# A two-layer graph network on one core: two messages and one pair's key rows moved in the fused edge stage

## The edit

Messages 2 and 3 of a block move from the even visit after it to the odd visit after that, behind the second product (`feed`) of the next block; messages 0 and 1 move from the block's own odd visit to the even visit after it. For that the messages 0, 2 and 3 get other banks (`bank_m`). The exponentials of the next visit's first two pairs are issued by ScalarE ahead of the gelus. VectorE's `scale_of` goes to the next even visit, `prepare` and `normalize` one pair later, `statistics` to the odd visit's last pair. In every odd visit the key rows of the second pair are not made by one-hot products but gathered by GpSimd from a new fp32 key table `kf_tab`, which the first stage stores, one store more per block. GpSimd's residual additions move into the middle of a visit's gathers.

```diff
@@ first stage, sync engine
                     sp.dma_start(qv_tab[b * P:(b + 1) * P, :], qvst[:, j, :, :].rearrange("p c d -> p (c d)")).then_inc(stored[j], 16)
+                    sp.wait_ge(qkv_taken, 2 * b + 2)
+                    sp.dma_start(kf_tab[b * P:(b + 1) * P, :], kf[:, b % NK, :]).then_inc(stored[j], 16)
@@ first stage, vector engine
                     if b >= NK:
+                        dve.wait_ge(stored[(b - NK) % NST], 48 * ((b - NK) // NST) + 48)
@@ fused stage, helpers
+            def bank_m(m, c):
+                if m < LASTM:
+                    return bank_y(m) if c == 0 else bank_x(m)
+                return (bank_y(m), bank_x(m))[c % 2]
+            def gathered(v, j):
+                return v % 2 == 1 and j == 1
+            def keys_before(v):
+                return sum(not gathered(a, j) for a in range(v) for j in range(PAIRS))
+            def keys_upto(v, j):
+                return keys_before(v) + sum(not gathered(v, i) for i in range(j + 1))
@@ fused stage, gpsimd
+                        if t % 2 and gathered(v, t // 2):
+                            gather_keys(v, t // 2)
+                        if t == 3 and v >= 1 and out_of(v - 1) is not None:
+                            residual(out_of(v - 1))
+                        if t == 5 and before(v):
+                            shift_result(before(v) - 1)
+                def gather_keys(v, j):
+                    if v >= 2:
+                        pool.wait_ge(k_used, PAIRS * (v - 2) + j + 1)
+                    for t in (2 * j, 2 * j + 1):
+                        pool.indirect_dma_start(
+                            out=kg[:, t % 2, :], out_offset=None, in_=kf_tab,
+                            in_offset=bass.IndirectOffsetOnAxis(ap=dsti[:, v * T + t:v * T + t + 1], axis=0)
+                        ).then_inc(kg_in, 16)
@@ fused stage, scalar engine
-                    weights(v, 0)
+                    if v % 2:
+                        weights(v, 2)
+                        weights(v, 3)
+                        if out:
+                            keep_messages(out - 1, 2)
+                        indicators(v + 1)
+                        weights(v + 1, 0)
+                        if out is not None:
+                            relu(out)
+                        if out:
+                            keep_messages(out - 1, 3)
+                        take(v)
+                        if out is not None:
+                            h1_features(out)
+                        weights(v + 1, 1)
+                        continue
                     if old is not None:
                         keep_messages(old, 0)
...
+                        keep_h1(old)
+                    weights(v, 2)
                     if old is not None:
                         keep_messages(old, 1)
...
                     if hid is not None:
                         y_features(hid)
+                    weights(v, 3)
                     if v + 1 < G:
                         indicators(v + 1)
+                        weights(v + 1, 0)
+                    take(v)
+                    if v + 1 < G:
+                        weights(v + 1, 1)
                     if hid is not None:
                         gelu(hid, 0)
                         gelu(hid, 1)
@@ fused stage, tensor engine: keys
+                    if gathered(v, j):
+                        return
...
+                    last_user = PAIRS * v + j - 2
+                    if last_user >= 0 and gathered(last_user // PAIRS, last_user % PAIRS):
+                        last_user -= 2
@@ fused stage, tensor engine: the order in a visit
+                    if v % 2:
+                        add_up(v, 0)
+                        add_up(v, 1)
+                        if out is not None:
+                            feed(out)
+                        keys(v + 1, 0)
+                        if out:
+                            message(out - 1, 2)
+                        turn(v + 1)
+                        add_up(v, 2)
+                        keys(v + 1, 1)
+                        if out:
+                            message(out - 1, 3)
+                        add_up(v, 3)
+                        carry(v)
+                        if out is not None:
+                            turn_h1(out)
+                        continue
                     keys(v, 2)
+                    add_up(v, 0)
                     if old is not None:
-                        message(old, 2)
-                    add_up(v, 0)
+                        message(old, 0)
                     keys(v, 3)
+                    add_up(v, 1)
                     if old is not None:
-                        message(old, 3)
-                    add_up(v, 1)
+                        message(old, 1)
                     if v + 1 < G:
                         keys(v + 1, 0)
+                        turn(v + 1)
                     if hid is not None:
                         turn_y(hid)
                     add_up(v, 2)
                     if hid is not None:
                         hidden(hid, 0)
+                    add_up(v, 3)
+                    carry(v)
+                    if v + 1 < G:
+                        keys(v + 1, 2)
+                        keys(v + 1, 3)
+                    if hid is not None:
                         hidden(hid, 1)
@@ fused stage, vector engine
+                def key_rows(v, j):
+                    bank = 2 * (j % 2)
+                    return kg if gathered(v, j) else ps[:, bank:bank + 2, 0:KW]
...
-                        elif v >= 1:
+                        elif v >= 1 and v % 2:
                             weigh(v - 1, 3)
-                        shift(j, own.n)
+                        shift(v, j, own.n)
                         if j == 1 and v + 1 < G:
                             to_window(v + 1)
-                        if hid is not None and j == 0:
+                        if before(v) is not None and j == 0:
+                            scale_of(before(v))
+                        if hid is not None and j == 1:
                             prepare(hid)
-                        if hid is not None and j == 1:
+                        if hid is not None and j == 2:
                             normalize(hid)
-                        if out is not None and j == 1:
-                            statistics(out)
-                        if out is not None and j == 2:
-                            scale_of(out)
+                        if v % 2 and j == 3:
+                            if out is not None:
+                                statistics(out)
+                            weigh(v, 3)
```

More of the change, by code:

```diff
@@ L77, in program @@
     qv_tab = nc.dram_tensor("qv_tab", (NP, 2 * D), FP32).ap()
+    kf_tab = nc.dram_tensor("kf_tab", (NP, KW), FP32).ap()
     k_tab = nc.dram_tensor("k_tab", (NPAD, 3 * KW), BF16).ap()
@@ L179, in program @@
             kst = cut([NST, 3, KW], BF16)
-            kf = cut([NK, D])
+            kf = cut([NK, KW])
             r1 = cut([NR, D])
@@ L254, in edge_piece @@
                                  a[lo * GE:hi * GE].rearrange("(g p t) -> p g t", p=EP, t=T)).then_inc(s_e, 16)
-                sp.wait_ge(zeroed, 3)
+                sp.wait_ge(zeroed, 4)
                 for c in range(NP, NPAD, P):
@@ L298, in _ @@
                 for j in range(NST):
-                    sp.wait_ge(stored[j], 32 * len(range(j, NBLK, NST)))
+                    sp.wait_ge(stored[j], 48 * len(range(j, NBLK, NST)))
                 sp.wait_ge(wof_ready, 1)
@@ L314, in _ @@
                 nc.gpsimd.memset(kst[:, :, :, D:KW], 0.0).then_inc(zeroed, 1)
+                nc.gpsimd.memset(kf[:, :, D:KW], 0.0).then_inc(zeroed, 1)
                 nc.gpsimd.memset(zero, 0.0).then_inc(zeroed, 1)
@@ L333, in split_keys @@
                     pool.wait_ge(kh_ready, b + 1)
-                    nc.gpsimd.tensor_tensor(r_b, kf[:, b % NK, :], kst[:, b % NST, 0, 0:D], ALU.subtract).then_inc(r1_ready, 1)
+                    nc.gpsimd.tensor_tensor(r_b, kf[:, b % NK, 0:D], kst[:, b % NST, 0, 0:D], ALU.subtract).then_inc(r1_ready, 1)
                     pool.wait_ge(r1_ready, b + 1)
@@ L404, in first_of_keys @@
                     act.wait_ge(qkv_taken, 2 * b + 2)
-                    nc.scalar.activation(kst[:, b % NST, 0, 0:D], kf[:, b % NK, :], ACT.Copy).then_inc(kh_ready, 1)
+                    nc.scalar.activation(kst[:, b % NST, 0, 0:D], kf[:, b % NK, 0:D], ACT.Copy).then_inc(kh_ready, 1)
                 def norms(b):
@@ L411, in norms @@
                                          accum_out=nrm[:, 0, b:b + 1]).then_inc(sq_ready, 1)
-                    nc.scalar.activation(sq[:, b % NR, 1, :], kf[:, b % NK, :], ACT.Square,
+                    nc.scalar.activation(sq[:, b % NR, 1, :], kf[:, b % NK, 0:D], ACT.Square,
                                          accum_out=nrm[:, 1, b:b + 1]).then_inc(sq_ready, 1)
@@ L563, in take @@
                     if b >= NST:
```

(63 more changed lines are left out.)

24 lines of the change are left out of this document (3 added, 21 removed).

## What the kernel has to compute

```python
h = relu(layernorm(x));  qkv = (layernorm(h)*ga + ba) @ Wqkv + bqkv     # layer 0, 8 heads
scores = einsum('ehd,ehd->eh', q[src], k[dst])
e = exp(scores - m[dst]);  s = segment_sum(e, dst)
agg = segment_sum(v[src] * (e / s[dst])[:, :, None], dst)
x1 = h + agg
y  = gelu((layernorm(x1)*gr + br) @ W_in + b_in) @ W_out + b_out                # 256 -> 1024 -> 256
x  = x + x1 + y
h  = relu(layernorm(x))                                               # layer 1, 8 relations
h_all = einsum('ni,rio->nro', h, einsum('rb,bio->rio', comp, basis))
agg = segment_sum(h_all[src, edge_type], dst)
out = x + layernorm(gelu(agg + h @ loop_w + h_bias + h)) * gamma + beta
```

## The kernel as it stood

| | before |
|---|---|
| time, median of 3 | 1506.63 us (1505.65 to 1509.54) |
| profiled execution: its own time / span | 1506.64 / 1504.7 us |
| PE busy, whole span | 1178.4 us (78%) |
| DVE busy | 908.4 us (60%) |
| GpSimd busy | 894.6 us (59%) |
| ACT busy | 458.6 us (30%) |
| granted TensorE clock, mean | 0.913 of full |

### Profiler output for the unedited kernel

One profiled execution on the slowest core, in us unless ns is written; L12 is line 12 of the kernel. 1 busy time (PEld: TensorE's weight loads), 2 busy tenths in 40 slices (PEclk: granted clock), 3 DMA queues, 4 the chain that ended last, 5 costly groups with the idle time before them and its releaser, 6 DMA issues. The chain is left out here.

```text
span 1504.7 us, 18550 instructions
## 1 busy us (share of the span) xinstructions
PE 1178.4 (78%) x5463; PEld 860.7 (57%) x5463; DVE 908.4 (60%) x2801; ACT 458.6 (30%) x1150; POOL 894.6 (59%) x959
## 2 busy tenths in 40 slices
PE   5875779999899999889999888656667666676763
PEld 2443667777677777666777765434444444444542
DVE  4664877767777767777777775123444444444445
ACT  5553234443444454344454343200000000000000
POOL 1665775555555555556555541067777777777772
PEclk9998999999999999999999999957777888878787
DMA  6648886766666666666666641134444444444442
GB/s 212 154 130 260 258 250 202 226 222 208 217 202 204 220 228 200 197 198 205 195 225 205 200 152 59 49 92 125 125 131 133 132 123 133 132 124 133 131 125 82
DMA packets 137073, 255.68 MB, mean 170 GB/s; under 512 B 40426, under 2 KB 85460, under 8 KB 134026
## 3 DMA queue, kind: packets, MB, share of 16 engines
q0 software_dynamic: 50176, 154.19, 34.1%
q1 hardware_dynamic: 85834, 99.10, 20.7%
q10 hardware_dynamic: 960, 1.18, 0.2%
HBM read 192.76 MB, written 61.63 MB: 169 GB/s over the span
## 5 line engine op out<-in xcount | busy, mean ns | idle before, releaser
L1093 POOL DMA_INDIRECT arena<-qv_tab,srcs x392 | 397.3, 1014 | 312.9 <-PE ps L1289 223.8
L1687 POOL DMA_INDIRECT arena<-h_all,typs x392 | 376.9, 962 | 148.0 <-issue 145.9
L1751 PE MATMUL ps<-arena 128*128 128x256 f32 x784 | 278.6, 494 | 175.7 <-DMA arena<-h_all,typs 169.9
L1751 PEld LDWEIGHTS ps<-arena 128*128 128x128 f32 x784 | 172.6, 240 | 267.7 <-DMA arena<-h_all,typs 204.3
L1289 PE MATMUL ps<-arena 128*128 128x264 f32 x784 | 218.1, 401 | 74.0 <-DVE arena L1437 73.5
L1289 PEld LDWEIGHTS ps<-arena 128*128 128x128 f32 x784 | 137.9, 191 | 125.1 <-DVE arena L1437 95.7
L1500 DVE TENSOR_TENSOR arena<-arena,ps 128x512 f32<-128x512 f32 x196 | 134.2, 685 | 106.4 <-PE ps L1278 99.0
L1344 PE MATMUL ps<-wrel,arena 128*128 128x512 f32 x400 | 188.9, 598 | 1.7 <-ACT arena L1182 1.7
L1278 PE MATMUL ps<-arena 128*128 128x264 bf16 x1176 | 166.9, 279 | 13.1 <-DMA arena<-k_tab 11.3
L1278 PEld LDWEIGHTS ps<-arena 128*128 128x128 bf16 x1176 | 144.1, 145 | 40.3 <-issue 23.7
L1701 ACT ACTIVATE arena<-ps 128x256 f32<-128x256 f32 x49 | 18.8, 384 | 427.5 <-PE ps L1763 397.8
(11 more groups left out here) (162 smaller groups left out, 1403.1 us busy)
## 6 DMA issues: line engine op xcount, KB each, us to landing
h_all<-arena SPq DMA_DIRECT2D x23, 1024.0 KB, 6.1
arena<-dst SPq DMA_DIRECT2D x49, 256.0 KB, 4.1
rel<-arena SPq DMA_DIRECT2D x77, 128.0 KB, 1.9
arena<-k_tab SPq DMA_DIRECT2D x49, 198.0 KB, 2.8
att<-arena SPq DMA_DIRECT2D x52, 132.0 KB, 2.9
qv_tab<-arena SPq DMA_DIRECT2D x25, 256.0 KB, 3.2
arena<-qv_tab,srcs POOLq DMA_INDIRECT x392, 4.4
arena<-h_all,typs POOLq DMA_INDIRECT x392, 2.8
```

Source lines behind the costliest of these rows:

```text
L1093: pool.indirect_dma_start(out=rowbuf[:, u * T + t, 0:2 * D], out_offset=None, in_=qv_tab, in_offset=bass.IndirectOffsetOnAxis(ap=srcs[:, v ...
L1687: pool.indirect_dma_start(out=rowbuf[:, u * T + t, :], out_offset=None, in_=h_all[0:N * R, :], in_offset=bass.IndirectOffsetOnAxis(ap=typs ...
L1751: last = nc.tensor.matmul(ps[:, 6 + u, 0:D], ind[:, u, t, :], rowbuf[:, u * T + t, :], start=(t == 0), stop=(v == 0 and t == T - 1))
```

## A guess before measuring

TensorE was taken to set the fused stage's pace: floor 28.9 us a pair plus 1.0 of waits, saving 2.4 us on about 22 pairs, 53 us, against some 3 us. So 1506.6 - 50 = 1456 us, range 1436 to 1486.

## On the chip

New time over old: 0.9638, so faster.

| | before | after |
|---|---|---|
| time, median | 1507.25 us (1505.65 to 1510.36) | 1453.16 us (1449.57 to 1455.75) |
| ratio to before | | 0.9638 (95% interval 0.9624 to 0.9652) |
| span of the profiled execution | 1504.7 us | 1454.4 us |
| PE busy, whole span | 1178.4 us | 1172.0 us |
| GpSimd busy | 894.6 us | 937.1 us |

3.6% faster. The first view of the kernel after is the busy time of each engine in a stretch of the fused stage; it answers to the earlier trace rows. Columns: stretch, its length, busy time of PE, PEld, DVE, ACT and POOL with instructions in brackets, granted TensorE clock (1.00 is 2.4 GHz), DMA share, GB/s.

A forecast was written before the change was run, and what follows sets the result against it.

The forecast's parts named there:

- the loaded even visit: Fused stage's even visit, now holding normalisation and scale both; TensorE should wait there for weighted rows, estimated 1.0 us a pair.
- GpSimd isn't the limit: Fused stage: two more gathers of about 1.0 us on top of sixteen, some 20 of 30 us.
- The strongest way to slower: Even-visit waits over 3.4 us a pair, or equal gather delay, give all back: about 1512 us; slower had chance 0.07.

## Afterwards

### Why the prediction was right

The forecast was 1456 us with a range of 1436 to 1486 us; the kernel took 1453.16 us (ratio 0.9638, 0.9624 to 0.9652).

**The main cause.** The kernel is faster because TensorE no longer waits in the odd visit. Before, it stood 1.01 and 1.66 us there in each pair of visits for weighted rows, and the timelines of TensorE and VectorE show what these waits hung on:

```profile
466.75 3.62 PE L1328 MATMUL ps<-wout,arena 128*128 128x256 f32 x16
```

```profile
470.40 0.42 DVE L1473 TENSOR_TENSOR xs<-xs,ps 128x256 f32<-128x256 f32 x1 [1.50 <-PE ps L1328]
...
472.88 0.68 DVE L1437 TENSOR_TENSOR arena<-arena 128x512 f32<-128x512 f32 x1
...
476.87 0.68 DVE L1437 TENSOR_TENSOR arena<-arena 128x512 f32<-128x512 f32 x1
```

VectorE's statistics of the block (L1473) waited 1.50 us for TensorE's second product. From there VectorE worked without a wait: statistics (1.16 us) ahead of the weighting at 472.88, the scale's chain of small operations (1.99 us) ahead of the one at 476.87, and these are the two weightings that TensorE stood for. So TensorE waited for work that hung on its own product. In the new order the visit's first two sums stand ahead of the second product, the statistics and the scale come behind the visit's multiplications, and two messages lie in the time that VectorE takes from the second product to the relu. A pair of visits went from 32.27 to 29.55 us. Of these 2.72 us the new order as a whole is worth 2.02: with no key rows gathered at all, but with the new order and that pair's products placed early, a pair took 30.25 us and the kernel 1462.58 us. The gathered rows are worth the other 0.70 us, six products less on TensorE. Which piece of the order does how much is read from the timelines; no run moved the statistics and the scale alone.

**The parts need each other.** Gathered rows alone on the old kernel gave 1500.25 us, 0.6% less than before, and left both TensorE waits (1.01 and 1.67 us): VectorE no longer waited 3.74 us for key products, but 4.46 us for the exponential behind the gelus and then 0.99 us for the second product all the same. The new order with the odd visit's first two exponentials behind the gelus took 1627.91 us, since TensorE then stood up to 3.58 us ahead of the second product. The new order with all four messages in the even visit took 1542.63 us, 2.2% more than before, with 4.46 us of TensorE waits in the pair looked at. So no share of the 2.02 us can be given to messages or to exponentials; without either one the new order is slower than the old. The old order with only the exponentials moved was not tried; by the rows above VectorE would have come earlier to its wait for the second product, and TensorE's two waits would have stayed.

**Step by step.**
- *TensorE sets the pace, and its floor after the change is about 28.9 us a pair (32.3 less 2.7 idle less 0.7 of products).* Right: 29.55 us less the 0.90 us still idle is 28.65 us.
- *VectorE's work stays at 24.4 us a pair.* Right: 126.24/150 x 29.55 = 24.9 us.
- *Waits of 1.0 us a pair stay, in the loaded even visit.* Right in size and place, 0.17 + 0.73 = 0.90 us, and in part in its reason. VectorE's load is one part: from the statistics to the end of the even visit it works without a wait. The exponential behind the gelus is not: it makes VectorE wait 1.78 us, but TensorE has the second product to do. The part that was missed is that the wait of 0.73 us follows a weighting of 1.22 us instead of 0.68, which lies on an addition of GpSimd; that is 0.54 of the 0.90 us, as an estimate. With the additions moved back that weighting took 0.68 us again, the one before it 1.22 us, a pair 29.42 us and the kernel 1450.36 us. That the size came out is therefore partly luck.
- *GpSimd isn't the limit.* Right: 102.40 of 150 us busy, 20.2 us a pair, as the prediction had it. What was missed is that it can lengthen VectorE's operations without being full.
- *Saving 2.4 us on 22 pairs, 53 us.* A little low: 2.72 us a pair; from the carry of visit 7 to that of visit 48 the trace shows 56.62 + 2.59 = 59.2 us gained, of which about 2.6 us are single longer visits in the trace before, and 1.8 us a half of the hidden layer that now stands behind the carry and is paid there.
- *About 3 us against it, for 25 more stores in the projection stage and two messages behind the last visit.* Mis-sized: 8.2 us in the trace. The carry of visit 7 starts 2.6 us later. The fused stage's first product starts at 144.86 against 143.60 us, 1.3 us later, but the stores are not shown to be the reason: with the same stores and gathered rows alone on the old kernel it started at 143.81 us, and in the other runs with them between 144.09 and 147.12 us. Nor is the rest explained: the granted clock was 0.83 to 0.91 from 160 to 240 us against 1.00 before, while the kernel with the new order, the stores and no gathered rows reached the carry of visit 7 at 253.60 us, 2.5 us earlier than before. Why was not tested. Behind the carry of the last visit 5.6 us are lost. There now stand the half of the hidden layer (1.8 us), a wait for the gelus (2.18 us) and the two messages (3.4 us), and the second product takes 5.41 us instead of 3.72, with the granted clock at 0.69 from 866 to 870 us; against that TensorE's wait for the relu fell from 4.06 to 1.17 us. The two errors, 59.2 against 53 and 8.2 against 3, nearly cancel, so the total is closer than its terms: that is luck. The trace itself is 50 us shorter than the one before, the medians 54 us, as the profiled execution was a long one.
- *The strongest way to slower: over 3.4 us of waits a pair from the loaded even visit.* It did not happen, but the margin is thin: with the exponentials in another order the kernel was 8% slower than before, with the messages in another place 2% slower.

**What a row alone would have misled to.** The new order with the key rows by products again first took 1497.54 us, which seemed to give the gathered rows 44 us. That edit had put the second pair's products behind the carry, and VectorE waited 2.97 us for them. Moved ahead of the hidden layer, 35 of the 44 us came back.

**The gap and the wait behind it.** The Trainium skill, page "Perfetto Trace Analysis", section "Optimization Strategy", says to find the gaps of the engine that limits and what it waits for, then make that start sooner. This case agrees, with one addition: the waits that count are those behind the last point where the second engine waits for the limiting one. Ahead of the gaps VectorE waited 3.74 us for key products, 0.64 us for an exponential and last 1.50 us for the second product; with the first wait taken away the gaps stayed at 1.01 and 1.67 us.

### What to carry to other kernels

When the limiting engine waits for a second one, follow the second one's timeline back from the gap to its last wait. If that last wait is for a product of the limiting engine itself, longer waits further up have slack and taking them away gives nothing; what helps is less work of the second engine between that product and the gap, or other work of the limiting engine in it. Independent work of the limiting engine is worth most between its own product and the point where the other engines' chain on that product comes back. An experiment that puts a part back must also put it at a good place; look for the wait that the edit made before its time is believed.

### What the runs showed of the hardware

VectorE's `tensor_tensor` operations with both inputs in SBUF were longer when they met an addition of GpSimd: the subtraction of 16 columns took 162 ns with one input in PSUM and 979 ns with both in SBUF, when an addition of GpSimd (0.74 us) ran over it; with the additions elsewhere the same form took 168 ns (here as the group of that kernel from 350 to 650 us).

```profile
L1494 DVE TENSOR_TENSOR arena<-arena 128x16 f32<-128x16 f32 x10 | 1.7, 168 | 0.0
```

The weighting took 1.22 us instead of 0.68 in the same way, and multiplications with an input in PSUM stayed at 0.67 to 0.69 us throughout, also the one at 475.79 us that starts under an addition (475.30 us, 1.06 us long). The Trainium skill, page "SBUF — State Buffer", section "Who interferes with whom", says that a VectorE instruction with two SBUF inputs contends with a GpSimd instruction that reads SBUF, and that one with at most one SBUF input, outside the modes that use both port pairs, does not. These rows agree with both. So the gathered key rows had a second price, 0.8 us of VectorE's time a pair: the subtraction that took them from PSUM before takes them from SBUF now. TensorE has no wait in that visit, so it didn't reach the time.

TensorE's granted clock fell after long waits: with waits of 3.58 and 1.15 us in every pair it was 0.91 in the mean, at 0.50 (the 1.2 GHz level) from 484 to 490 us behind those two, and the second product took 5.32 us. In the kernel before, with waits of 1.01 and 1.66 us, it stayed at 1.00 from 350 to 500 us and that product took 3.62 us. Between them lies the kernel with all four messages in the even visit: behind a wait of 1.99 us the clock was 0.50 from 364 to 366 us in one pair, and 1.00 behind the same wait at 463 us in another. So in these runs a wait of 2 us and more could cost more than its own length.
